# Query and output projections with their high and low parts in half precision, of weights times 16

## The chip, the core and the metric

The kernel runs on one core of one Trainium2 chip. The time is device microseconds of one execution. Five engines work side by side and wait for each other through semaphores: TensorE (PE in the profile; PEld is its weight load), VectorE (DVE), ScalarE (ACT), GpSimd (POOL) and SyncE (SP), which here issues the transfers.

## What is computed

Two cross-attentions follow each other over x (4 batches of 2048 rows of 512) with a context of 77 rows for each batch. 16 heads of 32 columns each.

```python
# layer 0
xn = layernorm(x, gamma_x, beta_x);  fn = layernorm(ctx, gamma_f, beta_f)
q, k, v = xn @ Wq, fn @ Wk, fn @ Wv              # per head: 32 columns
y = softmax(q k^T / sqrt(32)) v
x1 = x + y
# layer 1
Q, K, V = x1 @ Wq.T + bq, ctx @ Wk.T + bk, ctx @ Wv.T + bv
c = softmax(Q K^T / sqrt(32)) V
out = layernorm(c @ W_o.T + b_o + x1) * ln_gamma + ln_beta
```

## The kernel before

The rows go through in 16 blocks of 512. A block is 4 tiles (t = 0 to 3) of 128 rows, and for each of the two layers 8 units (u): a tile and half of the heads. A round has 16 steps, 8 of layer 0 and then 8 of layer 1; the round is a loop body that repeats from block 2 on, and a few rounds at both ends are written out. The order in which each engine works through a step is fixed in the code: there is no scheduler. Two blocks are in the pipe at once, layer 0 of one beside layer 1 of the one before.

A step of TensorE does, in this order: it turns (transposes) the exponentiated scores of this unit (turn_prob, 5 matmuls against the identity, L735), multiplies the turned probabilities of the last unit with the values (weigh_values, 15 matmuls, L753), makes the scores of a later unit (make_scores, 6 matmuls of 308 columns, L725), and then one or two items of the tables plan, plan_0, plan_16 and plan_17 (do_misc). An item is either a transposition of a tile, 4 matmuls at L691 (zT, xT, cT: of the normalised x, of x1, of the layer-1 context), or a projection of 12 matmuls of 512 columns: qa (query of layer 0, L597), qb (query of layer 1, L597), wo (output, L705). An item in the first column of the table runs midway, between the sixth and the seventh matmul of the projection beside it. A block has 12 projections and 12 transpositions.

Each projection multiplies 4 slices of 128 of the contraction, and each slice three times: high with high, high with low, low with high. High is the value rounded to the narrow kind; low is what is left of it. Before the change the projections' parts are of the 4-byte kind fp32r (F32R) on both sides; the scores and the values are already made from half-precision (F16) parts.

Around an item stand two instructions. take_high on ScalarE (L864 for qa and qb, which adds the bias; L866 for the transposed tiles) reads the bank of PSUM that TensorE filled and rounds it; take_low on VectorE (L1086, L1089) reads the bank again and subtracts the high part. For wo there is no high part: take_low adds the bank to x1b (L1080). The end of take_low frees the bank for the next item, which waits on it (do_misc, s_low). The bank misc serves nearly all items of the second column.

VectorE's step is: the maximum of the next unit's scores (find_top, L1109), the take_low of the first-column item, the subtraction of the maximum (L1117), the take_low of the second-column item, the low parts of the turned probabilities (L1124, in two pieces, around the reciprocal L1132), statistics (L1032 or L1094 with L1037 or L1099) in some steps, and the division of the heads by the denominator (L1146). ScalarE's is: take_high of the second column, the high parts of the turned probabilities (L907), the exponential of the next unit (L902), and then the rest.

Ahead of the rounds the weights are loaded, split by ScalarE (weights_high) and VectorE (weights_low), and the keys and values of both layers are made with the same three products (L597 into scores, L631) and placed by transfers (L394).

## Time and profile before

| | |
|---|---|
| time, median of 3 runs | 1290.0 us (1289.39 to 1291.47) |
| span of the profiled execution | 1289.3 us |
| mean granted TensorE clock | 0.985 |
| TensorE busy | 1191.2 us, 9968 matmuls |
| VectorE busy | 1083.5 us |
| ScalarE busy | 788.4 us |
| GpSimd busy | 481.4 us |

Matmuls are pipelined: a matmul's recorded duration runs from its start until its last column is out, and the next one starts long before that. What a matmul costs the stream is therefore the distance between two starts, and not its duration. In the chain of waits a piece such as "x12" shows the time that the stream took for 12 of them. Durations on VectorE and ScalarE overlap in the same way: L1117 is recorded with 0.80 us at 630.98, and the next instruction starts at 631.70.

### The profile page before, as it was taken

Reading aid. Unit: us, or ns where it says so; the run is one execution under the profiler, and the core shown is the slowest. Engines: PE = TensorE matmul, PEld = TensorE weight load, DVE = VectorE, ACT = ScalarE, POOL = GpSimd, SP = SyncE. Lnnn points to the kernel's source line nnn. Section 1 sums busy time; section 2 is a strip of 40 time slices with the busy share of each in tenths; the row PEclk is TensorE's granted clock in tenths of the full one; section 3 lists DMA queues with packets and bytes.
Section 4 is the critical chain, followed back from the end, with each engine's and each line's share of the span. In section 5 each row is a group of like instructions: output and inputs, shape, how many; then the busy total and the mean of one; then the engine's idle time right before and its main releaser. Section 6 shows DMA issues by size and latency. Waiting matters only on the chain.

```text
span 1289.3 us, 29725 instructions
## 1 busy us (share of the span) xinstructions
PE 1191.2 (92%) x9968; PEld 983.4 (76%) x9968; DVE 1083.5 (84%) x2371; ACT 788.4 (61%) x1407; POOL 481.4 (37%) x783
## 2 busy tenths in 40 slices
PE   5877899999999999999999999999999999999796
PEld 4656688787787878788787888788787878788674
DVE  5757888888888888888888888888888888888875
ACT  3345665757566666667566666766666666665542
POOL 5202313525262433526252433525252342515242
PEclk9979999999999999999999999999999999999998
DMA  6343010202011020202011020202011020100001
GB/s 211 70 92 125 22 53 18 83 9 81 16 50 39 24 73 16 81 8 73 24 41 49 24 73 8 89 8 73 16 41 56 16 81 9 59 9 26 9 17 42
DMA packets 53620, 61.88 MB, mean 48 GB/s; under 512 B 24085, under 2 KB 24597, under 8 KB 53577
## 3 DMA queue, kind: packets, MB, share of 16 engines
q1 hardware_dynamic: 53577, 61.31, 15.0%
q8 instruction: 27, 0.44, 0.1%
q14 instruction: 16, 0.13, 0.0%
HBM read 26.44 MB, written 16.78 MB: 34 GB/s over the span
## 4 chain that ended last, share of the span: by engine, by line
PE 68%; DVE 17%; issue 7%; ACT 3%; SPq 2%; DMA 2%; DVEq 0%; POOL 0%; POOLq 0%; ACTq 0%
PE misc L597 27%; PE misc L705 14%; PE scores L725 10%; PE turned L735 7%; PE heads_out L753 6%; DVE xT L1089 4%; DVE probT L1124 3%; DVE top L1109 3%; PE scores L691 3%; SPq L394 2%; DVE prob L1117 2%; ACT q_all L864 1%; DVE x L1146 1%; DMA xin<-xnew 1%; DVE rden L1132 1%
## 5 line engine op out<-in xcount | busy, mean ns | idle before, releaser
L597 PE MATMUL misc<-xT,w_q 128*128 128x512 f32 x1476 | 388.9, 408 | 11.3 <-DVE xT L1089 9.9
L597 PEld LDWEIGHTS misc<-xT,w_q 128*128 128x128 f32 x1476 | 268.7, 189 | 72.7 <-DVE xT L1089 14.7
L725 PE MATMUL scores<-k_now,q_all 128*128 128x308 f16 x1536 | 246.2, 297 | 23.5 <-DVE xT L1089 17.3
L907 ACT ACTIVATE probT<-turned 128x384 f16<-128x384 f32 (+1 forms) x512 | 194.3, 434 | 119.0 <-PE turned L735 118.6
L1124 DVE TENSOR_TENSOR probT<-turned,probT 128x384 f16<-128x384 f32 (+1 forms) x512 | 235.9, 461 | 4.1 <-ACT probT L907 4.0
L902 ACT ACTIVATE prob<-prob 128x616 f32<-128x616 f32 x256 | 184.9, 722 | 51.5 <-DVE prob L1117 51.0
L1117 DVE TENSOR_TENSOR prob<-scores,top 128x616 f32<-128x616 f32 x256 | 203.4, 795 | 12.4
L735 PE MATMUL turned<-ident,prob 128*128 128x128 f32 x1280 | 185.1, 276 | 25.0 <-DVE probT L1124 21.2
L705 PE MATMUL misc<-w_o,cT 128*128 128x512 f32 x756 | 201.8, 410 | 0.1
L1109 DVE TENSOR_REDUCE top<-scores 128x8 f32<-128x616 f32 x256 | 199.8, 781 | 1.2 <-PE scores L725 1.1
L735 PEld LDWEIGHTS turned<-ident,prob 128*128 128x128 f32 x1280 | 151.8, 141 | 60.3 <-DVE probT L1124 17.1
L753 PE MATMUL heads_out<-v_now,probT 128*128 128x66 f16 (+1 forms) x3840 | 184.5, 200 | 3.5 <-DVE zc L1146 2.7
L725 PEld LDWEIGHTS scores<-k_now,q_all 128*128 128x128 f16 x1536 | 132.7, 98 | 70.6 <-DVE xT L1089 20.3
L753 PEld LDWEIGHTS heads_out<-v_now,probT 128*128 128x128 f16 x3840 | 176.5, 98 | 8.5 <-DVE zc L1146 3.8
L864 ACT ACTIVATE q_all<-misc,cols 128x512 f16<-128x512 f32 x123 | 84.6, 688 | 155.9 <-PE misc L597 155.9
L530 POOL TENSOR_TENSOR x1b<-x,rows_bc 128x512 f32<-128x512 f32 x64 | 82.2, 1286 | 216.9 <-DVE zc L1080 216.9
L705 PEld LDWEIGHTS misc<-w_o,cT 128*128 128x128 f32 x756 | 137.4, 190 | 28.2 <-DVE cT L1089 0.5
L475 POOL TENSOR_TENSOR rstd<-mv,eps 128x1 f32<-128x1 f32 (+1 forms) x129 | 25.4, 197 | 353.9 <-DVE mv L1037 262.9
L1086 DVE SCALAR_TENSOR_TENSOR q_all<-misc,cols,q_all 128x512 f16<-128x512 f32 x123 | 92.3, 751 | 69.2 <-ACT q_all L864 65.4
L518 POOL TENSOR_TENSOR x<-x,xin 128x512 f32<-128x512 f32 x64 | 82.1, 1283 | 125.0 <-DVE x L1146 125.0
L539 POOL TENSOR_TENSOR zc<-zc,rows_bc 128x512 f32<-128x512 f32 x61 | 77.7, 1274 | 69.3 <-ACT zc L873 69.3
L866 ACT ACTIVATE cT<-scores 128x512 fp32r<-128x512 f32 x63 | 37.7, 598 | 94.1 <-PE scores L691 94.0
(117 smaller groups left out, 1402.8 us busy)
## 6 DMA issues: line engine op xcount, KB each, us to landing
xnew<-x SPq DMA_DIRECT2D x64, 256.0 KB, 2.7
xin<-xnew SPq DMA_DIRECT2D x64, 256.0 KB, 2.7
result<-zc SPq DMA_DIRECT2D x64, 256.0 KB, 2.0
x1b<-w_turned SPq DMA_DIRECT2D x2, 1024.0 KB, 8.6
x<-w_turned SPq DMA_DIRECT2D x1, 1024.0 KB, 6.7
x<-wk SPq DMA_DIRECT2D x1, 1024.0 KB, 8.2
x1b<-wv SPq DMA_DIRECT2D x1, 1024.0 KB, 5.3
x<-wq SPq DMA_DIRECT2D x1, 1024.0 KB, 5.4
```

The source lines that it names most:

```text
L597: mm = pe.matmul(dst, w[a][:, k, g * P:(g + 1) * P], act[b][:, k, :], start=(n == 0), stop=(n == 3 * KC - 1))
L705: mm = pe.matmul(bank, cT[i][:, k, t * P:(t + 1) * P], w_o[j][:, k, :], start=(n == 0), stop=(n == 3 * KC - 1))
L725: mm = pe.matmul(scores[:, half, g, 0:GK], q[i][:, 2 * half + g, t * P:(t + 1) * P], k_now[layer][:, j, 2 * half + g, :], start=(r == 0), ...
L735: mm = pe.transpose(turned[:, c // 3, c % 3 * P:(c % 3 + 1) * P], prob[u % 2][:, c * P:(c + 1) * P], ident[:])
L753: mm = pe.matmul(y[:, h0 * VW:h1 * VW], pt[i][u % 2][:, c * P:(c + 1) * P], vnow(layer, j, half, s, h1 - h0), start=(c == 0 and i == HI an ...
L864: act.activation(dst, src, ACT.Identity, bias=cols[:, bias_col[kind], t:t + 1]).then_inc(s_high, 1)
L902: act.activation(p, p, ACT.Exp).then_inc(s_exp, 1)
L907: act.activation(probT[HI][u % 2][:, a:z], turned[:, part, 0:z - a], ACT.Copy).then_inc(s_phigh, 1)
L1086: dve.scalar_tensor_tensor(dst, src, cols[:, bias_col[kind], t:t + 1], high, ALU.add, ALU.subtract).then_inc(s_low, 1)
L1109: dve.tensor_reduce(mx, s, AX.X, ALU.max).then_inc(s_top, 1)
L1117: dve.tensor_tensor(prob[u % 2][:, 0:UK].rearrange("p (g h c) -> p g h c", g=2, c=C), s, mx.unsqueeze(3).to_broadcast([P, 2, GH, C]), ALU. ...
L1124: dve.tensor_tensor(probT[LO][u % 2][:, a:z], turned[:, part, 0:z - a], probT[HI][u % 2][:, a:z], ALU.subtract).then_inc(s_plow, 1)
```

## The change

The six weight tiles w_q0, w_q1, w_o (each with a high and a low part) and the four transposed activation tiles xT and cT become half precision instead of fp32r. So do the tiles that share their memory: the context's parts fT and the layer key and value weights wk and wv. All weights are multiplied by 16 (UP16) when they are split, so that their low parts stay in the normal range of half precision. What was computed from them is 16 times larger and is scaled back where it is next read: the keys and values at L987, L1005 and L1008, the output projection at L1080, and the scores, whose queries stay 16 times larger with biases that are multiplied by 16 too, in the exponential (scale 1/16, L902). L974, L1005 and L1080 turn from a tensor_tensor into a scalar_tensor_tensor, L1008 from a copy into a tensor_scalar. Two small tensor_scalars of 4 columns are new on VectorE at the start, and weights_high waits for the count of s_bks to reach 4 where it waited for the columns' transfer. All other instructions, their order and their waits stay as they were.

```diff
@@ -22,7 +5,6 @@
 from concourse import mybir
 
 F32 = mybir.dt.float32
-F32R = mybir.dt.float32r
 F16 = mybir.dt.float16
 ALU = mybir.AluOpType
 ACT = mybir.ActivationFunctionType
@@ -74,6 +56,9 @@
     UP = CH * P
     VW = HD + 1
     EPS = 1e-5
+
+    UP16 = 16.0
+    DOWN16 = 1.0 / UP16
     SCALE = 1.0 / float(np.sqrt(np.float32(HD)))
     BC = B * C
 
@@ -213,9 +198,9 @@
         ident = sb("ident", [P, P])
         ones = sb("ones", [P, P])
 
-        w_q0 = [sb(f"w_q0_{i}", [P, KC, D], F32R) for i in range(2)]
-        w_q1 = [sb(f"w_q1_{i}", [P, KC, D], F32R) for i in range(2)]
-        w_o = [sb(f"w_o_{i}", [P, KC, D], F32R) for i in range(2)]
+        w_q0 = [sb(f"w_q0_{i}", [P, KC, D], F16) for i in range(2)]
+        w_q1 = [sb(f"w_q1_{i}", [P, KC, D], F16) for i in range(2)]
+        w_o = [sb(f"w_o_{i}", [P, KC, D], F16) for i in range(2)]
         k_all = [sb(f"k_all{l}", [P, B, 2, H // GH, C], F16) for l in range(2)]
         v_all = [sb(f"v_all{l}", [P, B, 2, 2 * SLOTS, VW], F16) for l in range(2)]
 
@@ -229,8 +214,8 @@
         zc = sb("zc", [P, TILES, D])
         x1 = sb("x1", [P, TILES, D])
         x1b = sb("x1b", [P, TILES, D])
-        xT = [sb(f"xT{i}", [P, KC, ROWS], F32R) for i in range(2)]
-        cT = [sb(f"cT{i}", [P, KC, ROWS], F32R) for i in range(2)]
+        xT = [sb(f"xT{i}", [P, KC, ROWS], F16) for i in range(2)]
+        cT = [sb(f"cT{i}", [P, KC, ROWS], F16) for i in range(2)]
         staging = B * 2 * H * VW
         q_all = sb("q_all", [P, 2 * KC * ROWS + max(2 * KC * ROWS, staging)], F16)
         qT = [[q_all[:, (2 * l + i) * KC * ROWS:(2 * l + i + 1) * KC * ROWS].rearrange("p (k r) -> p k r", k=KC)
@@ -799,9 +784,9 @@
                 if n in (2, 3, 5, 6):
                     act.wait_ge(s_kvmade, {2: KC, 3: 2 * KC, 5: 4 * KC, 6: 4 * KC}[n])
                 if scale is None:
-                    act.activation(high[:], raw[:], ACT.Copy).then_inc(s_whigh, 1)
-                    return
-                act.wait_ge(s_cols, 16 * 6)
+                    act.activation(high[:], raw[:], ACT.Copy, scale=UP16).then_inc(s_whigh, 1)
+                    return
+                act.wait_ge(s_bks, 4)
                 for k in range(KC):
                     ins = act.activation(high[:, k, :], raw[:, k, :], ACT.Copy, scale=cols[:, scale, k:k + 1])
                 ins.then_inc(s_whigh, 1)
@@ -899,7 +884,7 @@
             def exponent(layer, b, u):
                 act.wait_ge(s_sub, unit(layer, b, u))
                 p = prob[u % 2][:, 0:UK]
-                act.activation(p, p, ACT.Exp).then_inc(s_exp, 1)
+                act.activation(p, p, ACT.Exp, scale=DOWN16).then_inc(s_exp, 1)
 
             def prob_high(layer, b, u):
                 for part, (a, z) in enumerate(((0, 3 * P), (3 * P, UP))):
@@ -964,18 +949,18 @@
                 high, low = fT[LAYERS[q]]
                 dve.tensor_copy(high, fnT).then_inc(s_fsplit, 1)
                 dve.wait_ge(s_fsplit, 2 * q + 1)
-                dve.tensor_tensor(low, fnT, high.bitcast(F32), ALU.subtract).then_inc(s_fsplit, 1)
+                dve.tensor_tensor(low, fnT, high, ALU.subtract).then_inc(s_fsplit, 1)
 
             def weights_low(n):
                 _, scale, (high, low) = jobs[n]
                 raw = w_raw[RAW[n]]
                 dve.wait_ge(s_whigh, n + 1)
                 if scale is None:
-                    dve.tensor_tensor(low[:], raw[:], high[:].bitcast(F32), ALU.subtract).then_inc(s_wlow, 1)
+                    dve.scalar_tensor_tensor(low[:], raw[:], UP16, high[:], ALU.mult, ALU.subtract).then_inc(s_wlow, 1)
                     return
                 for k in range(KC):
                     ins = dve.scalar_tensor_tensor(low[:, k, :], raw[:, k, :], cols[:, scale, k:k + 1],
-                                                   high[:, k, :].bitcast(F32), ALU.mult, ALU.subtract)
+                                                   high[:, k, :], ALU.mult, ALU.subtract)
                 ins.then_inc(s_wlow, 1)
 
             def key_full(q, g):
@@ -984,7 +969,7 @@
                 dve.wait_ge(s_kvmade, 2 * KC * q + g + 1)
                 if n > 2:
                     dve.wait_ge(s_klow, n - 2)
-                dve.tensor_scalar(kf[g % 2], key_bank(g)[:, 0:BC], SCALE, cols[:, BKS if LAYERS[q] else ZERO, g:g + 1],
+                dve.tensor_scalar(kf[g % 2], key_bank(g)[:, 0:BC], SCALE * DOWN16, cols[:, BKS if LAYERS[q] else ZERO, g:g + 1],
                                   ALU.mult, ALU.add).then_inc(s_kfull, 1)
 
             def key_low(q, g):
@@ -1002,10 +987,11 @@
                     dve.wait_ge(s_vlow, n - 2)
                 if LAYERS[q]:
                     dve.wait_ge(s_rows, 16)
-                    dve.tensor_tensor(vf[b % 2][0:C, :], value_bank(b)[0:C, :], bv_bc[0:C, :],
-                                      ALU.add).then_inc(s_vfull, 1)
+                    dve.scalar_tensor_tensor(vf[b % 2][0:C, :], value_bank(b)[0:C, :], DOWN16, bv_bc[0:C, :],
+                                             ALU.mult, ALU.add).then_inc(s_vfull, 1)
                 else:
-                    dve.tensor_copy(vf[b % 2][0:C, :], value_bank(b)[0:C, :]).then_inc(s_vfull, 1)
+                    dve.tensor_scalar(vf[b % 2][0:C, :], value_bank(b)[0:C, :], DOWN16, None,
+                                      ALU.mult).then_inc(s_vfull, 1)
 
             def value_low(q, b):
                 n = B * q + b + 1
@@ -1050,7 +1036,9 @@
 
             dve.tensor_scalar(cols[:, BKS, :], cols[:, BK, :], SCALE, None, ALU.mult).then_inc(s_bks, 1)
             dve.memset(cols[:, ZERO, :], 0.0).then_inc(s_bks, 1)
-            dve.wait_ge(s_bks, 2)
+            dve.tensor_scalar(cols[:, GX, :], cols[:, GX, :], UP16, None, ALU.mult).then_inc(s_bks, 1)
+            dve.tensor_scalar(cols[:, BQ, :], cols[:, BQ, :], UP16, None, ALU.mult).then_inc(s_bks, 1)
+            dve.wait_ge(s_bks, 4)
             dve.wait_ge(s_fsplit, 2)
             for k in range(KC):
                 dve.wait_ge(s_cturn, k + 1)
@@ -1077,7 +1065,8 @@
                 if kind == "wo":
                     dve.wait_ge(s_misc, MISC.done(kind, t, b))
                     dve.wait_ge(s_x1b, b * TILES + (t + 1))
-                    dve.tensor_tensor(zc[:, t, :], bank_of(kind, t, b), x1b[:, t, :], ALU.add).then_inc(s_low, 1)
+                    dve.scalar_tensor_tensor(zc[:, t, :], bank_of(kind, t, b), DOWN16, x1b[:, t, :], ALU.mult,
+                                             ALU.add).then_inc(s_low, 1)
                     return
                 dve.wait_ge(s_high, SPLIT.done(kind, t, b))
                 dst, src = high_low(kind, t, b, LO)
@@ -1086,7 +1075,7 @@
                     dve.scalar_tensor_tensor(dst, src, cols[:, bias_col[kind], t:t + 1], high, ALU.add,
                                              ALU.subtract).then_inc(s_low, 1)
                 else:
-                    dve.tensor_tensor(dst, src, high.bitcast(F32), ALU.subtract).then_inc(s_low, 1)
+                    dve.tensor_tensor(dst, src, high, ALU.subtract).then_inc(s_low, 1)
 
             def last_stats(b, t):
 
@@ -1198,7 +1187,7 @@
                             second_part(b, t)
                         if isinstance(m, int) and m == -1 and layer == 1 and u == 0:
                             dve.wait_ge(s_bias0, KC)
-                            dve.tensor_copy(cols[:, BQ0, :], key_bank(1)[:, 0:KC]).then_inc(s_bq0, 1)
+                            dve.tensor_scalar(cols[:, BQ0, :], key_bank(1)[:, 0:KC], UP16, None, ALU.mult).then_inc(s_bq0, 1)
                             dve.wait_ge(s_bq0, 1)
 
                         if isinstance(m, int) and (m, layer, u) == (-1, 1, 1):
```

## Rows read from the trace of the kernel before

**Rows 1.** The page, part 1: busy time, share of the span, instructions.

```profile
PE 1191.2 (92%) x9968; PEld 983.4 (76%) x9968; DVE 1083.5 (84%) x2371; ACT 788.4 (61%) x1407; POOL 481.4 (37%) x783
```

**Rows 2.** The page, part 4: the chain that ended last, by engine and line.

```profile
PE 68%; DVE 17%; issue 7%; ACT 3%; SPq 2%; DMA 2%; DVEq 0%; POOL 0%; POOLq 0%; ACTq 0%
PE misc L597 27%; PE misc L705 14%; PE scores L725 10%; PE turned L735 7%; PE heads_out L753 6%; DVE xT L1089 4%; DVE probT L1124 3%; DVE top L1109 3%; PE scores L691 3%; SPq L394 2%; DVE prob L1117 2%; ACT q_all L864 1%; DVE x L1146 1%; DMA xin<-xnew 1%; DVE rden L1132 1%
```

**Rows 3.** The chain in order of time: start us, us, what.

```profile
660.08 0.79 PE scores L725 x6
660.87 2.81 PE misc L705 x12
663.67 0.55 PE turned L735 x5
664.22 0.55 PE heads_out L753 x15
...
665.56 2.79 PE misc L597 x12
```

**Rows 4.** Timeline of TensorE: start us, us, engine line op out<-in xcount.

```profile
15.81 4.37 PE L597 MATMUL scores<-xT,cT 128*128 128x308 f32 x30
...
606.28 0.96 PE L725 MATMUL scores<-k_now,q_all 128*128 128x308 f16 x6
```

**Rows 5.** Groups by form, TensorE: names, shapes, xcount | busy us, mean ns | idle before.

```profile
L597 PEld LDWEIGHTS misc<-xT,w_q 128*128 128x128 f32 x1476 | 268.7, 189 | 72.7 <-DVE xT L1089 14.7 <-DVE q_all L1086 1.7
L725 PE MATMUL scores<-k_now,q_all 128*128 128x308 f16 x1536 | 246.2, 297 | 23.5 <-DVE xT L1089 17.3 <-DVE q_all L1086 4.4 <-DVE cT L1089 0.7
...
L725 PEld LDWEIGHTS scores<-k_now,q_all 128*128 128x128 f16 x1536 | 132.7, 98 | 70.6 <-DVE xT L1089 20.3 <-issue 7.7 <-DVE q_all L1086 5.7
```

**Rows 6.** Groups by form, VectorE and ScalarE.

```profile
L1124 DVE TENSOR_TENSOR probT<-turned,probT 128x384 f16<-128x384 f32 x256 | 140.6, 549 | 4.1 <-ACT probT L907 4.0
...
L907 ACT ACTIVATE probT<-turned 128x384 f16<-128x384 f32 x256 | 124.2, 485 | 119.0 <-PE turned L735 118.6
...
L1086 DVE SCALAR_TENSOR_TENSOR q_all<-misc,cols,q_all 128x512 f16<-128x512 f32 x123 | 92.3, 751 | 69.2 <-ACT q_all L864 65.4
...
L1089 DVE TENSOR_TENSOR cT<-scores,cT 128x512 fp32r<-128x512 f32 x63 | 43.5, 691 | 51.9 <-ACT cT L866 51.9
L1080 DVE TENSOR_TENSOR zc<-misc,x1b 128x512 f32<-128x512 f32 x63 | 43.0, 682 | 4.3 <-PE misc L705 4.2
L866 ACT ACTIVATE cT<-scores 128x512 fp32r<-128x512 f32 x63 | 37.7, 598 | 94.1 <-PE scores L691 94.0
```

**Rows 7.** Timeline of VectorE, one round's middle; idle before in square brackets.

```profile
617.73 0.75 DVE L1086 SCALAR_TENSOR_TENSOR q_all<-misc,cols,q_all 128x512 f16<-128x512 f32 x1 [0.44 <-ACT q_all L864]
...
626.65 0.79 DVE L1117 TENSOR_TENSOR prob<-scores,top 128x616 f32<-128x616 f32 x1
627.52 0.75 DVE L1086 SCALAR_TENSOR_TENSOR q_all<-misc,cols,q_all 128x512 f16<-128x512 f32 x1
...
630.98 0.80 DVE L1117 TENSOR_TENSOR prob<-scores,top 128x616 f32<-128x616 f32 x1
631.70 0.68 DVE L1080 TENSOR_TENSOR zc<-misc,x1b 128x512 f32<-128x512 f32 x1
...
635.84 0.69 DVE L1089 TENSOR_TENSOR cT<-scores,cT 128x512 fp32r<-128x512 f32 x1 [0.83 <-ACT cT L866]
```

**Rows 8.** TensorE's timeline around the same wo projection.

```profile
628.38 3.07 PE L705 MATMUL misc<-w_o,cT 128*128 128x512 f32 x12
...
633.07 1.67 PE L597 MATMUL misc<-xT,w_q 128*128 128x512 f32 x6
```

**Rows 9.** Windows: us; PE, PEld, DVE, ACT, POOL busy; granted clock; DMA share, GB/s.

```profile
637.00:645.30 8.30, 6.93 (x88) 5.81 (x85) 8.20 (x18) 6.09 (x14) 2.53 (x2) 1.00 0.08 32
645.30:677.50 32.20, 32.20 (x254) 26.92 (x253) 27.42 (x63) 20.90 (x36) 19.04 (x28) 1.00 0.12 41
90.50:97.30 6.80, 5.47 (x35) 4.46 (x35) 5.97 (x13) 3.60 (x8) 1.12 (x4) 0.50 0.48 145
```

## The prediction

> **What bounds the kernel now.** I read the page's busy times first: TensorE is busy 92% of the span, VectorE 84% [rows 1]. Busy time of TensorE says little, because matmuls overlap, so the second view is the chain that ended last. 68% of it is TensorE and 17% VectorE, and the projections alone (L597 and L705 into the bank misc) are 27% and 14% of the span [rows 2]. The third view is that chain in order of time: in a step with a projection the stream of TensorE has no gap. Scores 0.79, projection 2.81, turning 0.55, heads 0.55 us, and the next scores follow at once [rows 3]. Twelve of the sixteen steps of a round look like this. The remaining ones, with transpositions only, are paced by VectorE (L1117, L1089 and the like on the chain [rows 3]): from 637.0 to 645.3 us VectorE is busy 8.20 of 8.30 us and TensorE 6.93; in the stretch behind it, 645.3 to 677.5 us, TensorE is busy all of 32.20 us and VectorE 27.42 [rows 9]. So the projections are on the path, and anything that shortens their matmuls shortens the run, as long as VectorE keeps up.
>
> **The projections' matmuls.** There are 192 projections (12 a block, 16 blocks) of 12 matmuls, 2304 in all. The change takes none away. What it can change is the distance between two of them. Now that is (2.81 + 2.79) / 24 = 0.2333 us for 512 columns [rows 3]. 41% of 1289.3 us is 528.6 us, or 2266 matmuls at that distance [rows 2], so practically all lie on the chain.
>
> No half-precision matmul of 512 columns runs before the change, but both kinds run at 308. The six of the scores take 0.79 us in the chain [rows 3], 0.1317 us each. In the 4-byte kind, 30 of the key projections take 4.37 us; less the last one's tail (297 ns of duration less one distance; the half-precision group has this duration [rows 5]) this is (4.37 - 0.30) / 29 = 0.140 us each [rows 4]. The granted clock here is the 2.4 GHz level, at which 308 columns are 0.128 us and 512 are 0.2133. The 4-byte kind lies 9% over this at both sizes (0.140 against 0.128, 0.2333 against 0.2133), as if each column cost more; half precision lies 3 ns over. For half precision at 512 I take 0.2133 + 0.003 = 0.2163 us, a saving of 0.017 us. The bounds: all of the excess goes, 0.020 us; or half precision is slow in proportion, 0.1317 x 512 / 308 = 0.219, a saving of 0.0144. Times 2266: 38.5 us, between 32.6 and 45.3.
>
> TensorE: Matmul & The Clock Gate of the Trainium skill (back-to-back issue gap) gives N / 2.4 + 2.5 ns at the full clock whatever the size. The half-precision scores agree (131.7 against 130.8 ns) and the 4-byte rows do not (233.3 against 215.8). By the rule the saving would be 17.5 ns each, 39.7 us.
>
> **The weight loads.** A load's record is 189 ns in the 4-byte kind and 98 ns in half precision [rows 5]. Behind a running stream both are hidden: at 308 columns the 4-byte stream keeps 0.140 us, far under 0.2333 with the same loads, so the load is not what spaces the 512-column matmuls. It shows only where a projection starts after a wait, which happens about once a round (17 waits of L597's loads for xT, 14.7 us in all [rows 5]). Up to 0.09 us each makes 1.5 us; I count 1 us.
>
> **VectorE and ScalarE.** The take_low of a transposed tile changes its output from fp32r to half precision. L1124 already writes half precision from the same two kinds of input: 549 ns at 384 columns. 128 columns more at the 0.96 per ns that a step from 256 to 512 shows in such rows would be 682, against 691 now [rows 6]. ScalarE's high part: 485 ns at 384 against 598 at 512 in the old kind [rows 6]; the difference of 113 ns for 128 columns is what the columns cost. Both: no change, within 10 ns. L1080 becomes a scalar_tensor_tensor. The nearest such row is L1086, 751 ns against 682 [rows 6], so up to 0.07 us each, four a block; with a constant instead of a column it may be less, down to nothing. 64 times 0.07 are 4.5 us of VectorE's time. What covers them: L1080 starts at 631.70 and ends at 632.38, and the next projection, which waits for its bank, starts at 633.07 [rows 7, 8]. That is 0.69 us of slack; after the change the projection comes 0.20 us earlier and L1080 ends 0.07 us later, so 0.4 us are left. I cost it at nothing. Only the last one of the run is bare: 0.07 us. The scale in the exponential and in ScalarE's copies are operands of instructions that run anyway.
>
> **Does VectorE keep up?** After the change a projection step is 0.20 us shorter (12 x 0.017). In the step ending at 617.73 VectorE sits idle for 0.44 us before L1086 [rows 7], so 0.24 are left. The tightest step has a transposition midway: L1117 starts at 626.65, and L1086 at 627.52 [rows 7]. Where nothing holds it back the next instruction follows L1117 after 0.72 us (630.98 to 631.70 in another step), so 0.15 us are idle. Transposition and L1117 keep their distance, and only the six matmuls behind the transposition are shorter, by 0.10 us. So 0.05 us are left. After the wo step VectorE finds 0.83 us of idle time before 635.84 [rows 7], which takes up what it is behind. In the whole stretch of 32.20 us VectorE has 4.8 us idle [rows 9]; eight projections take 1.6 of them. So I expect that it keeps up everywhere, with little to spare.
>
> **The head and the tail.** Until about 95 us the chain is the loads, the split and the placing transfers (SPq and DMA, 4% together [rows 2]). Some 20 four-byte matmuls on it save under half a microsecond, the scalar_tensor_tensors of the weights cost 0.07 us each. I count nothing.
>
> **The sum.** 38.5 + 1 = 39.5 us. The profiled span is 1289.3 us and the median of the runs 1290.0, so 0.7 us lie around it. 1290.0 - 39.5 = 1250.5 us.
>
> **Rivals.**
> *The array does the same work in both kinds, and the 9% are the width of a row.* If the distance at 512 columns comes from writing the whole 2 KB of a PSUM bank, half precision gains nothing and the time is 1290 us, less perhaps 1 us. Against it: the 4-byte kind shows the same 9% at 308 columns, where half precision doesn't. The 308-column rows disagree with it as far as the distance goes.
>
> *VectorE takes over in the steps with wo.* It runs through without idle time from 627.52 to 632.34, and starts L1080 at 631.70, 0.25 us after the projection's last matmul is out (628.38 + 3.07 = 631.45) [rows 7, 8]. If it can't make up for this, the four wo steps of a block gain nothing and pay 0.07 us: 64 x (0.204 + 0.07) = 17.5 us, so 1268 us. Against it stand the 0.83 us of idle time in the next step.
>
> *The clock falls in the stretch that VectorE paces.* The slower side. From 90.5 to 97.3 us TensorE, busy 5.47 of 6.80 us, ran at the granted clock 0.50, that is 1.2 GHz [rows 9]; from 637.0 to 645.3, busy 6.93 of 8.30, it kept 2.4 GHz. Both are close to 80%. Half precision takes no work from that stretch itself but makes TensorE finish what lies around it earlier. A fall of 6.8 us costs 3.4 us of TensorE's work, in 14 rounds 48 us: 1250.5 + 48 = 1298 us. From 39.5 / 14 = 2.8 us a round on, the change loses. Against it: the stretch holds no projection, so its mixture of work and gaps is the same as before.
>
> **Chances.** My forecast 0.83, with its own range of 1243 to 1257 us (the bounds of the distance, 32.6 and 45.3 us, and a microsecond on both sides); VectorE taking over 0.08; no gain 0.05; clock 0.04. The range that should hold the time 8 times in 10: 1243 to 1261, which takes in part of the second case. A difference of 0.2% (2.6 us) is about what a measurement of this kernel can tell. Faster 0.92, within it 0.04, slower 0.04.
>
> **What would show it.** The chain after should have 12 projection matmuls in about 2.60 us, in place of 2.80, and a round of 70.5 in place of 73.05 us; six scores still 0.79. L1080 near 0.75 us and no wait of TensorE for zc L1080. L1089 and L866 unchanged within 10 ns. The granted clock 1.00 between 140 and 1264 us. The prediction is wrong if the 12 matmuls take 2.8 us, or if they take 2.6 and the round stays over 71.5 us; then new idle time of TensorE will name the wait.

## The result, and the profile after

| | before | after |
|---|---|---|
| time, median | 1289.7 us (1289.27 to 1291.47, 4 runs) | 1250.0 us (1249.69 to 1250.88, 4 runs) |
| ratio to before, 95% interval | | 0.9694 (0.968 to 0.9708) |
| span of the profiled execution | 1289.3 us | 1248.3 us |

39.7 us faster, where 39.5 were forecast. In what follows L582, L690 and L710 are the lines that were L597, L705 and L725 (the projections qa and qb, the projection wo, the scores); L1068 was L1080, L1075 was L1086, L1078 was L1089, L1106 was L1117, L1113 was L1124. The kernels of the experiments have a few lines more or less, so their numbers differ by 1 to 6: L583, L586 and L599 are also the projections qa and qb.

The page's busy times and the shares of its chain that ended last, after the change:

```profile
PE 1147.0 (92%) x9968; PEld 780.4 (63%) x9968; DVE 1080.9 (87%) x2373; ACT 788.5 (63%) x1407; POOL 477.9 (38%) x783
...
PE misc L582 25%; PE misc L690 13%; PE scores L710 11%; PE turned L720 7%; PE heads_out L738 7%; DVE xT L1078 4%; DVE probT L1113 3%; PE scores L676 3%; DVE top L1098 3%; SPq L379 2%; DVE prob L1106 2%; DVE x L1135 1%; ACT probT L892 1%; DMA xin<-xnew 1%; DVE rden L1121 1%
```

Against [rows 1, 2]: TensorE's share is 92% both times, so it says nothing of what was gained. The projections' part of the chain fell from 41% of 1289.3 us to 38% of 1248.3 us, that is from 529 to 474 us (each of these is a sum of two whole per cents, good to some 13 us either way). VectorE has the same work in a shorter span. The weight loads' busy time fell by 203 us, five times as much as the run: they lie beside the matmuls, and nearly all of that is covered.

The chain of waits after the change, in order of time (start us, us, what), from the end of the stretch that VectorE paces into the next one:

```profile
594.09 0.69 DVE xT L1078
...
594.92 2.75 PE misc L582 x12
597.67 0.55 PE turned L720 x5
598.21 0.55 PE heads_out L738 x15
598.76 0.79 PE scores L710 x6
599.55 2.59 PE misc L582 x12
...
608.94 2.59 PE misc L690 x12
...
616.42 0.79 DVE prob L1106
```

Set against [rows 3], the only pieces that changed are those of the projections: 2.59 us for 12 matmuls in place of 2.79 and 2.81. Scores, turning and heads are what they were. The same part of the chain before the change, for the projection that starts after the wait for xT:

```profile
613.93 3.04 PE misc L597 x12
...
618.85 2.79 PE misc L597 x12
```

Behind the wait the twelve went from 3.04 to 2.75 us, 0.29 less, where a projection in mid-stream gained 0.20. The other 0.09 us is what the record of a weight load lost (189 to 98 ns, [rows 5] and below), and nothing hides the first load there.

One whole round of the changed kernel, from the first projection behind that wait to the same place a round later, and the page's rows of the forms that the forecast spoke of. The window's columns are us; PE, PEld, DVE, ACT, POOL busy; granted clock; DMA share; GB/s:

```profile
594.92:665.42 70.50, 68.08 (x608) 46.83 (x609) 63.94 (x145) 47.39 (x87) 28.90 (x48) 1.00 0.13 45
```

```profile
L582 PE MATMUL misc<-xT,w_q 128*128 128x512 f16 x1476 | 345.4, 379 | 11.4 <-DVE xT L1078 9.9 <-DVE q_all L1075 1.5
...
L690 PE MATMUL misc<-w_o,cT 128*128 128x512 f16 x756 | 180.8, 383 | 0.2 <-DVE cT L1078 0.2
L582 PEld LDWEIGHTS misc<-xT,w_q 128*128 128x128 f16 x1476 | 142.8, 98 | 159.5 <-DVE xT L1078 14.7 <-DVE q_all L1075 1.7
...
L1075 DVE SCALAR_TENSOR_TENSOR q_all<-misc,cols,q_all 128x512 f16<-128x512 f32 x123 | 92.3, 751 | 43.6 <-ACT q_all L849 41.9
...
L1078 DVE TENSOR_TENSOR cT<-scores,cT 128x512 f16<-128x512 f32 x63 | 43.5, 691 | 42.2 <-ACT cT L851 42.2
L1068 DVE SCALAR_TENSOR_TENSOR zc<-misc,x1b 128x512 f32<-128x512 f32 x63 | 43.0, 682 | 4.3 <-PE misc L690 4.2
L851 ACT ACTIVATE cT<-scores 128x512 f16<-128x512 f32 x63 | 37.6, 597 | 87.6 <-PE scores L676 87.5
```

The same window before the change:

```profile
613.93:687.01 73.08, 70.66 (x609) 58.81 (x609) 64.08 (x145) 47.40 (x87) 29.08 (x48) 1.00 0.13 43
```

A round is 73.08 us before and 70.50 after. TensorE is without work for 73.08 - 70.66 = 2.42 us of it before and 70.50 - 68.08 = 2.42 us after: no wait came and none went. All of the 2.58 us lies inside the stream: 144 matmuls by 0.0175 us are 2.52, and the first load is 0.09. The waits of L582's loads for xT come to 14.7 us in all, as before ([rows 5]).

### The profile page after: what moved, and what is told of

The parts are those of the page before. It is cut to its first block, busy times and chain, and to the rows that moved or that the text cites. A ratio compares the mean times of both kernels' runs of the same rounds, so it can differ in the third digit from the quotient of the medians.

```text
span 1248.3 us, 29727 instructions
## 1 busy us (share of the span) xinstructions
PE 1147.0 (92%) x9968; PEld 780.4 (63%) x9968; DVE 1080.9 (87%) x2373; ACT 788.5 (63%) x1407; POOL 477.9 (38%) x783
## 4 chain that ended last, share of the span: by engine, by line
PE 66%; DVE 16%; issue 7%; ACT 3%; SPq 2%; DMA 2%; DVEq 0%; POOL 0%; POOLq 0%; ACTq 0%
PE misc L582 25%; PE misc L690 13%; PE scores L710 11%; PE turned L720 7%; PE heads_out L738 7%; DVE xT L1078 4%; DVE probT L1113 3%; PE scores L676 3%; DVE top L1098 3%; SPq L379 2%; DVE prob L1106 2%; DVE x L1135 1%; ACT probT L892 1%; DMA xin<-xnew 1%; DVE rden L1121 1%
## 5 line engine op out<-in xcount | busy, mean ns | idle before, releaser
L582 PE MATMUL misc<-xT,w_q 128*128 128x512 f16 x1476 | 345.4, 379 | 11.4 <-DVE xT L1078 9.9
L710 PE MATMUL scores<-k_now,q_all 128*128 128x308 f16 x1536 | 247.3, 297 | 26.7 <-DVE xT L1078 17.4
L582 PEld LDWEIGHTS misc<-xT,w_q 128*128 128x128 f16 x1476 | 142.8, 98 | 159.5 <-DVE xT L1078 14.7
L1113 DVE TENSOR_TENSOR probT<-turned,probT 128x384 f16<-128x384 f32 (+1 forms) x512 | 235.5, 460 | 3.8 <-ACT probT L892 3.8
L1106 DVE TENSOR_TENSOR prob<-scores,top 128x616 f32<-128x616 f32 x256 | 203.4, 794 | 12.4
L690 PE MATMUL misc<-w_o,cT 128*128 128x512 f16 x756 | 180.8, 383 | 0.2 <-DVE cT L1078 0.2
L710 PEld LDWEIGHTS scores<-k_now,q_all 128*128 128x128 f16 x1536 | 133.3, 98 | 74.0 <-DVE xT L1078 20.4
L1075 DVE SCALAR_TENSOR_TENSOR q_all<-misc,cols,q_all 128x512 f16<-128x512 f32 x123 | 92.3, 751 | 43.6 <-ACT q_all L849 41.9
L690 PEld LDWEIGHTS misc<-w_o,cT 128*128 128x128 f16 x756 | 74.4, 99 | 74.0 <-issue 2.6
L879 ACT ACTIVATE k_now<-k_all 32x616 f16 (+1 forms) x128 | 91.8, 717 | 2.3
```

The source lines that it names most:

```text
L582: mm = pe.matmul(dst, w[a][:, k, g * P:(g + 1) * P], act[b][:, k, :], start=(n == 0), stop=(n == 3 * KC - 1))
L690: mm = pe.matmul(bank, cT[i][:, k, t * P:(t + 1) * P], w_o[j][:, k, :], start=(n == 0), stop=(n == 3 * KC - 1))
L710: mm = pe.matmul(scores[:, half, g, 0:GK], q[i][:, 2 * half + g, t * P:(t + 1) * P], k_now[layer][:, j, 2 * half + g, :], start=(r == 0), ...
L879: act.activation(k_now[layer][r, :, :, part * C:(part + 1) * C], src[r], ACT.Copy)\
L1075: dve.scalar_tensor_tensor(dst, src, cols[:, bias_col[kind], t:t + 1], high, ALU.add, ALU.subtract).then_inc(s_low, 1)
L1106: dve.tensor_tensor(prob[u % 2][:, 0:UK].rearrange("p (g h c) -> p g h c", g=2, c=C), s, mx.unsqueeze(3).to_broadcast([P, 2, GH, C]), ALU. ...
```

## Experiments

**The scalings without the narrow kind.** The tiles are fp32r again, everything else is as after the change. One line of the edit is shown; w_q1, w_o, xT and cT change alike, and where VectorE reads a high part the old bitcast is back.

```diff
-        w_q0 = [sb(f"w_q0_{i}", [P, KC, D], F16) for i in range(2)]
+        w_q0 = [sb(f"w_q0_{i}", [P, KC, D], F32R) for i in range(2)]
...
```

> The kernel after, with the projections' weight and activation tiles in the 4-byte kind again; the factor 16 and every instruction that came with it stay. Theory (the whole gain is the distance between two projection matmuls): 1290 us, within 1.5 us of the kernel before, 12 matmuls in about 2.80 us. Rival (the changed forms of instructions, or the order of values, carry part of it, or cost something that the narrow kind makes good): if the scalar_tensor_tensor for the output projection costs 0.07 us on the path in 64 places, 1294 us; if the forms bring a part of the gain, under 1287 us.

Measured: 1288.5 us (1285.84 to 1291.75, 10 runs) beside 1289.9, ratio 0.999 (0.998 to 0.9999). Its groups by form:

```profile
L583 PE MATMUL misc<-xT,w_q 128*128 128x512 f32 x1476 | 388.3, 407 | 11.3 <-DVE xT L1079 9.9 <-DVE q_all L1076 1.5
...
L1069 DVE SCALAR_TENSOR_TENSOR zc<-misc,x1b 128x512 f32<-128x512 f32 x63 | 43.0, 682 | 4.3 <-PE misc L691 4.2
```

Everything but the kind is worth next to nothing: a gain of 1.5 us, 2.6 at the far end of its interval. The scalar_tensor_tensor with a constant takes the 682 ns of the tensor_tensor it replaced [rows 6].

**Only the projections qa and qb narrow.** w_o and cT stay fp32r; the key and value weights, which shared their memory, have narrow tiles of their own. Two lines of the edit:

```diff
-        w_o = [sb(f"w_o_{i}", [P, KC, D], F16) for i in range(2)]
+        w_o = [sb(f"w_o_{i}", [P, KC, D], F32R) for i in range(2)]
...
-        cT = [sb(f"cT{i}", [P, KC, ROWS], F16) for i in range(2)]
+        cT = [sb(f"cT{i}", [P, KC, ROWS], F32R) for i in range(2)]
```

> The kernel after, with the output projection alone (w_o and cT) in the 4-byte kind; the first key and value weights get tiles of their own so that they stay in half precision. Theory: 64 of 192 projections lose 12 x 17.3 ns, 13.3 us, so 1263.3 us (1262 to 1265). Rival 'VectorE takes over in the steps with wo' (these four steps a round gained nothing in the kernel after): 1250 us, no difference to the kernel after, since they would be paced by VectorE either way.

Measured: 1263.2 us (1262.36 to 1263.73, 4 runs), ratio 0.9791 (0.9774 to 0.9807), as expected. Its chain has both kinds side by side, qa and qb (L583) narrow and wo (L691) wide:

```profile
605.40 2.59 PE misc L583 x12
...
614.78 2.80 PE misc L691 x12
```

The wo projections alone are worth 13.1 us, and 768 matmuls by 0.0175 us are 13.4. So the wo steps give all that they hold; by the rival that VectorE takes over in them, this kernel would have had the time of the full change.

**Each matmul of 512 columns of the projections cut into two of 256, in the kernel before.** Bank, bytes and columns stay. The matmul's size changes, and with it the number of weight loads, which doubles: each half loads its weights again. The sum is no longer whole, since both halves of the first product carry the start flag (my reading, not shown); the kernel serves for its times alone. The edit in qa and qb, that in wo is alike:

```diff
-                    mm = pe.matmul(dst, w[a][:, k, g * P:(g + 1) * P], act[b][:, k, :],
...
+                    wide = act is xT
+                    for c0, c1 in ((0, 256), (256, 512)) if wide else ((0, BC),):
+                        mm = pe.matmul(dst[:, c0:c1], w[a][:, k, g * P:(g + 1) * P], act[b][:, k, c0:c1],
...
```

> The kernel before (4-byte kind), with each projection matmul of 512 columns cut into two of 256 columns, so 24 a projection and twice the weight loads. Theory (the 4-byte moving operand costs more per column: 512 take 233.3, 308 take 140 ns, so 0.455 ns a column): 24 x 0.1166 = 2.80 us a projection, no change, 1290 us. Rival (writing a whole bank of 512 columns costs 20 ns): 24 x 0.1095 = 2.63 us, and about 1250 us. Third case (the 4-byte weight load, 109 ns apart in the transpositions, adds to each matmul): well over 3 us a projection and over 1320 us.

Measured once: 1299.6 us, beside 1289.9. I had expected no change, and 2.80 us for a projection. Its chain in order of time:

```profile
621.35 2.87 PE misc L599 x24
```

24 halves take 2.87 us, 0.1196 each. Two make 0.239, against 0.2333 for the whole. Were the excess the price of a full bank's width, two halves would have taken 2 x 0.1092 (256 columns at 2.4 GHz are 0.1067 us, and half precision lies 2.5 ns over its columns, 0.2158 against 0.2133). This run alone can't rule out that the doubled loads ate such a gain. The 308 columns can: they fill 1232 of a bank's 2048 bytes and show the same 9%, at 0.140 us, where the halves show that the loads allow 0.1196. So the bank's width is refuted, by the two together.

Columns alone, at 0.455 ns each, give 0.1401 us at 308 and 0.2330 at 512, where 0.140 and 0.2333 were measured, but 0.1165 at 256. The halves lie 3 ns over that, which is the miss of my expectation. Whether these 3 ns belong to the matmul or to the second load isn't shown.

**How far VectorE keeps up: fewer products.** From the changed kernel one, two or four of the twelve products of each projection are left out (the text of each run says which).

The edit in wo, with one product left out; `out` is (6, 12) and (3, 6, 9, 12) in the others, and qa and qb have the same lines:

```diff
+                    out = (12,)
...
+                            if n in out:
+                                continue
```

> The kernel after, with one of the twelve products of every projection in the rounds left out (the last low-high one), so part of the computation is missing. It takes 0.216 us from each projection, a little more than the change itself did. Theory (idle time of VectorE left after the change: about 0.2 us in a plain step, 0.06 us in one with a transposition midway): most of it is still gained, 192 x 0.216 = 41.5 us at full, and I expect 70 to 90% of it: 1213 to 1221 us. Rival (VectorE bounds the round from here on): under a third of it, over 1237 us.

> The same with two products of each projection left out (the last low-high one of either half). Full gain would be 83 us. Theory: the second step gains less than the first, since the idle time in plain steps is used up: 1185 to 1200 us; with the run of eight matmuls at 1165.7 us the curve then bends between eleven and eight. Rival (no bend; TensorE paces the round all the way to ten): 1167 us.

> The kernel after, with the low-high product of each slice left out of every projection in the rounds, 8 matmuls in place of 12, so part of the computation is missing. If TensorE still bounded every projection step, 192 x 4 x 0.216 = 166 us would go: 1084 us. Theory: VectorE has 0.2 us of idle time in a plain step and 0.05 us in one with a transposition midway, and paces the rest; with 64 us of VectorE's work in a round, and its own waits, the round can't go much below 65 to 67 us from 70.5: 1165 to 1200 us. Rival (VectorE's idle time is only slack that it makes for itself, and it could go faster): near 1100 us.

The three kernels' windows of a round, first eleven products:

```profile
578.79:646.83 68.04, 65.51 (x597) 45.44 (x597) 63.62 (x145) 47.27 (x87) 28.87 (x48) 1.00 0.14 46
```

ten:

```profile
565.12:631.55 66.43, 63.61 (x584) 43.80 (x585) 63.23 (x145) 47.75 (x86) 28.97 (x48) 1.00 0.14 47
```

and eight:

```profile
561.14:626.95 65.81, 60.01 (x561) 41.33 (x561) 63.16 (x145) 48.45 (x87) 28.90 (x48) 1.00 0.14 48
```

| products | time, us | ratio (95%) | round, us | TensorE without work in it | VectorE busy in it |
|---|---|---|---|---|---|
| 12 | 1250.0 | 0.9694 | 70.50 | 2.42 | 91% |
| 11 | 1209.6 | 0.937 (0.9353 to 0.9386) | 68.04 | 2.53 | 94% |
| 10 | 1180.5 | 0.9145 (0.913 to 0.916) | 66.43 | 2.82 | 95% |
| 8 | 1165.7 | 0.904 (0.9025 to 0.9055) | 65.81 | 5.80 | 96% |

A product in all projections is 192 x 0.2158 = 41.4 us. The first one left out brings 40.5 us (98%), the second 29.0 (70%), the next two together 14.9 (18% of 82.9). These are differences of medians from different chips, on which the kernel before differed by up to 1.7 us. The rounds say the same more finely: 2.46 of the 2.59 us that a product holds in a round (95%), then 1.61 (62%), then 0.62 of 5.18 (12%). Eleven (expected 1213 to 1221) and ten (1185 to 1200) missed on the better side: I had VectorE's slack too small. Eight came out at the lower end of 1165 to 1200. VectorE's timeline around the start of a wo step in the kernel with eleven (start us, us, engine, line, operation; L1081 is take_low of a query projection, L1074 that of wo, L1084 that of a transposed tile) has no idle time:

```profile
620.70 0.79 DVE L1112 TENSOR_TENSOR prob<-scores,top 128x616 f32<-128x616 f32 x1
621.40 0.74 DVE L1081 SCALAR_TENSOR_TENSOR q_all<-misc,cols,q_all 128x512 f16<-128x512 f32 x1
622.06 0.55 DVE L1119 TENSOR_TENSOR probT<-turned,probT 128x384 f16<-128x384 f32 x1
```

and TensorE's, beside it, has no wait either:

```profile
621.44 0.95 PE L716 MATMUL scores<-k_now,q_all 128*128 128x308 f16 x6
622.23 2.54 PE L697 MATMUL misc<-w_o,cT 128*128 128x512 f16 x11
```

L1081 ends at 622.14, and the projection that writes into the bank it frees starts at 622.23, after the turning, the heads and the scores of its step. That distance is VectorE's reserve. It may run without a pause for some steps, and fall behind, before anybody waits; here 0.09 us of it are left. At ten products it is used up. TensorE's waits (what waits, releaser: us in all, times, longest), first after the change:

```profile
PEld misc L582 <- DVE xT L1078: 14.7, 17, 2.1
...
PEld misc L582 <- DVE q_all L1075: 1.7, 2, 1.1
```

with ten products:

```profile
PEld misc L586 <- DVE xT L1084: 14.7, 17, 2.1
PEld misc L586 <- DVE q_all L1081: 14.0, 51, 1.1
```

and with eight:

```profile
PEld misc L586 <- DVE q_all L1081: 38.4, 57, 1.1
PEld misc L586 <- DVE zc L1074: 22.6, 41, 0.6
```

The wait for a bank that take_low (q_all) frees goes from 2 times to 51 and 57, and with eight products the one for zc has come up to 41. With eleven it is still 2 times and 1.7 us. This is the rival that the prediction called "VectorE takes over": it is real, but it begins only with the second product left out.

**A buffer for zT, and its transpositions spread.** VectorE paces two stretches of a round, in which three steps hold two transpositions each and no projection. zT gets tiles of its own in the memory that the narrow kind freed, and the table takes one transposition out of each stretch (zT0 and xT0) and puts it into a step with a projection; in the second kernel only those of zT move.

```diff
-            (0, 4): (None, "qb1"), (0, 5): (None, "qb2"), (0, 6): (None, "qb3"), (0, 7): ("zT0", "zT1"),
-            (1, 0): ("zT2", "zT3"), (1, 1): (None, "qa0"), (1, 2): (None, "qa1"), (1, 3): ("cT0", "qa2"),
-            (1, 4): (None, "wo0"), (1, 5): ("cT1", "qa3"), (1, 6): ("xT0", "xT1"), (1, 7): ("xT2", None)}
+            (0, 4): (None, "qb1"), (0, 5): (None, "qb2"), (0, 6): ("zT0", "qb3"), (0, 7): ("zT1", "zT2"),
+            (1, 0): ("zT3", None), (1, 1): (None, "qa0"), (1, 2): (None, "qa1"), (1, 3): ("cT0", "qa2"),
+            (1, 4): ("xT0", "wo0"), (1, 5): ("cT1", "qa3"), (1, 6): ("xT1", None), (1, 7): ("xT2", None)}
...
+        zT = [sb(f"zT{i}", [P, KC, ROWS], F16) for i in range(2)]
```

> The kernel after, with a buffer of its own for the turned normalised x (zT), in the memory that half precision sets free, so that the transpositions can start before the query projection of the other layer has read xT. In the table, zT0 moves beside qb3, xT0 beside wo0, and the three steps with two transpositions each keep fewer: zT1 and zT2, then zT3 alone, xT1 alone, xT2 alone. Theory (two stretches of a round are paced by VectorE, about 7 us each, with 0.6 us of VectorE's work for a transposition): two transpositions leave them, 1.2 us a round or 19 us in all, less what VectorE lacks in the steps that take them in: 1231 us, between 1228 and 1240. Rival (VectorE has no idle time worth the name left in the projection steps: what it is relieved of in one place holds TensorE up in the other): 1250 us, no gain.

> The same with the zT part of it alone (zT0 beside qb3, zT1 and zT2 together, zT3 alone; the xT items stay where they were). Theory: one transposition leaves a stretch that VectorE paces, 0.6 us a round: 1240 us, halfway between the kernel after and the run with both parts. Rival: no gain, 1250 us.

Measured: 1246.5 us (1244.73 to 1249.22, 5 runs, ratio 0.9659, 0.9642 to 0.9677) and 1248.3 us (1247.96 to 1250.36, 4 runs, 0.9675, 0.9658 to 0.9693). Both expectations missed: 1231 and 1240 us were expected, 19 us of the first and half of that of the second. The timeline of TensorE in the first:

```profile
591.16 0.77 PE L721 MATMUL turned<-ident,prob 128*128 128x128 f32 x5 [0.77 <-DVE probT L1114]
...
592.79 0.96 PE L711 MATMUL scores<-k_now,q_all 128*128 128x308 f16 x6 [0.32 <-DVE zT L1079]
...
608.74 0.60 PE L677 MATMUL scores<-ident,x 128*128 128x128 f32 x4
609.18 1.46 PE L691 MATMUL misc<-w_o,cT 128*128 128x512 f16 x6
```

and its window of a round:

```profile
592.79:663.07 70.28, 68.00 (x608) 46.97 (x609) 64.02 (x145) 47.91 (x86) 28.96 (x49) 1.00 0.14 45
```

Where the moved transposition went, between the halves of wo0, nobody waits for VectorE, but it takes TensorE 609.18 - 608.74 = 0.44 us, in a step where TensorE is the one that everything waits for; and where it left, 0.77 and 0.32 us of waiting stay. A round is TensorE's work and its time without work. The work can't fall by moving it (68.00 and 68.08 us), and the time without it only fell from 2.42 to 2.28 us; the 19 us expected needed 1.2 us less of it. The first kernel does beat the change, by some 3 us: 0.22 us in each round, and its interval (0.9642 to 0.9677) ends just below those of the changed kernel (0.968 to 0.9708, and 0.9678 to 0.9704 when it was run again below), though the two never ran side by side. For the second kernel the intervals overlap, and a gain isn't shown.

**The second spread, and the changed kernel once more.** zT's part is as in the last two kernels; xT's transpositions are spread over more steps in two ways, of which the first is

```diff
-            (1, 4): (None, "wo0"), (1, 5): ("cT1", "qa3"), (1, 6): ("xT0", "xT1"), (1, 7): ("xT2", None)}
+            (1, 4): ("xT0", "wo0"), (1, 5): ("cT1", "xT1"), (1, 6): (None, "qa3"), (1, 7): ("xT2", None)}
```

and the second has (1, 4): (None, "wo0"), (1, 5): ("cT1", "xT0"), (1, 6): ("xT1", "qa3").

> The kernel after with its own buffer for zT, and a table that sets apart two steps without a projection: xT0 beside wo0, cT1 and xT1 in one step without a projection, then qa3 alone, then xT2 alone. The own_buffer run gained only 0.22 us a round, since a transposition that leaves a stretch paced by VectorE costs TensorE 0.44 us where it goes. Theory (VectorE may run late without holding TensorE up, as the runs with fewer products showed, so a step that VectorE paces costs nothing when a projection step stands behind it): the second stretch, which holds TensorE up for 0.2 + 0.7 + 0.4 us a round before, shrinks to the wait for qa3, 0.2 to 0.5 us; 0.8 us a round, 1236 us (1230 to 1243). Rival (the scores of the next unit wait for qa3 just as long as the stretch was): 1246 to 1252 us.

> The same idea with other places: wo0 alone, cT1 and xT0 in a step without a projection, xT1 midway in qa3, xT2 alone. Here the transposition inside qa3 delays the end of qa3 by 0.44 us, but stands beside TensorE's own work. Theory: as own_spread2, within 5 us of it. Rival: the wait for qa3 grows by the transposition, 1246 us and more.

> The kernel after, unchanged, on the chip on which the two new tables run, so that they can be compared with it directly. 1250 us, ratio 0.969 to the kernel before.

Measured: 1259.0 us (1257.01 to 1259.87, 5 runs, 0.976, 0.9747 to 0.9773), 1254.0 (1253.5 to 1254.92, 4 runs, 0.9724, 0.9709 to 0.9738), and the changed kernel 1249.7 (1248.18 to 1251.78, 5 runs, 0.9691, 0.9678 to 0.9704). Slower than the change by 9 and 4 us, where 1236 us, a gain of 14, was expected. TensorE's timeline in the slower of them:

```profile
620.04 0.96 PE L711 MATMUL scores<-k_now,q_all 128*128 128x308 f16 x6 [0.59 <-DVE cT L1079]
...
621.35 2.76 PE L583 MATMUL misc<-zT,w_q 128*128 128x512 f16 x12 [0.34 <-DVE xT L1079]
...
625.75 0.96 PE L711 MATMUL scores<-k_now,q_all 128*128 128x308 f16 x6 [0.54 <-DVE q_all L1076]
...
628.56 0.96 PE L711 MATMUL scores<-k_now,q_all 128*128 128x308 f16 x6 [0.32 <-DVE xT L1079]
```

These are 1.79 us of waits, where the changed kernel has 1.38 in the same stretch (0.21, 0.74 and 0.43). Its window of a round:

```profile
597.60:668.69 71.09, 68.03 (x608) 46.95 (x608) 64.11 (x145) 47.70 (x86) 28.95 (x49) 1.00 0.14 44
```

TensorE is without work for 3.06 us of it, against 2.42 in the changed kernel, and 14 rounds by 0.64 are the 9 us. An item in either column brings VectorE 0.6 to 0.7 us; spreading the items makes more steps in which it is late, instead of a few. The waits are shown; that this is why they come in these steps is my reading of the table.

## Why the prediction was right

**The projections' matmuls** (38.5 us forecast). Right in kind and nearly in size: 2.59 / 12 = 0.2158 us against 0.2163 forecast. I had taken half a nanosecond too much because I added the 3 ns of the scores, a number rounded from pieces of six. With 0.0175 us saved, the 2304 matmuls give 40.3 us. The Trainium skill's rule in TensorE: Matmul & The Clock Gate (back-to-back issue gap), N / 2.4 + 2.5 ns, which the page gives for a matmul by itself, gives an estimate of 215.8 ns for 512 columns. The trace agrees with it for half precision (2.59 / 12); for fp32r it is 17.5 ns short of what the projections take on average at the full clock, in every run here. For a sustained stream of 512 columns the same section of the Trainium skill gives 131 ns, and the streams here, at 215.8, don't agree with that.

**The weight loads** (1 us). 0.09 us behind a wait, as the chain pieces of 3.04 and 2.75 us show; if it is the same behind all 17, about 1.5 us, the upper end of what was priced.

**L1080** (up to 0.07 us each, counted nothing). It was nothing without any cover: 682 ns before and after. The cover was there too: in the changed kernel L1068 ends 0.58 us before the next projection starts (643.85 and 644.43), where the prediction left 0.4.

**Does VectorE keep up?** Yes, but the working was too narrow. It read the slack from VectorE's idle time in front of an instruction (0.24, 0.05 us); the runs with eleven and ten products show that what counts is the distance to the consumer, and that another 0.21 us a step was to be had nearly for nothing. At eleven products the 0.05 us of the midway step were overrun, and TensorE waited only 0.11 us more in a round (2.53 against 2.42). A small slip in the same working: the 32.20 us of [rows 9] hold seven projections, not eight, which take 1.4 of VectorE's 4.8 us.

**What was to be seen.** The round of 70.5 us came out at 70.50. L1078 and L851 are unchanged to 1 ns, and no wait of TensorE for zc L1068 is there. The granted clock is 1.00 over the round, and from 140 to 1198 us; the mean over the run is 0.984, 0.985 before.

**The sum's frame.** One term was taken wrongly. I put 0.7 us around the profiled span, the difference between 1289.3 us and the median of other executions. The profiled execution after the change took 1250.17 us, its span 1248.3: 1.9 us lie around it, and it will have been so before (span 1289.3, execution near 1291.5, since 2.1 to 2.3 us lie around the span in the other executions of that kernel). Span against span the change brought 41.0 us, median against median 39.7, and 40.3 when the changed kernel was run again; the terms as measured add up to 40.3 + 1.5 = 41.8. So the mechanism and its size are right, but that 39.5 meets 39.7 to 0.2 us is luck: the sum of the terms was too small by 2.3 us, and two medians of few runs happen to lie closer together than the spans. The prediction also named L1117 and L1089 as pieces of the chain of [rows 3], where they don't stand; [rows 2] has them (2% and 4%). The slope of 0.96 per ns stands in no row that it showed; 256 and 512 columns at 411 ns (L1146) and 682 ns (L1080) give it, but L1124's own step from 256 to 384 columns, 373 to 549 ns, doesn't.

**The rivals.** The bank's width: refuted by the 308 columns and the halves together. The same work in both kinds: one pass for each was the prediction's conclusion from its page, and distances that are 8% and not a factor apart fit it, but they are not equal. The clock: no fall in the round. VectorE: refuted at twelve products, by the run with wo in the 4-byte kind.

**Open.** Whether the 4-byte moving or the 4-byte stationary operand costs the time. Both were changed together in every kernel here; one of each kind wasn't tried. That the excess over 2.4 GHz goes from 12 ns at 308 moving columns to 20 at 512, with the same 128x128 stationary tile, speaks for the moving one; that it is 13 at 256 doesn't. Nor is it known why the 4-byte distance isn't one number (below).

## What to carry to other kernels

Where a stream of matmuls is the chain itself, its price is the distance between starts; read it from the chain of waits, at two sizes, and a few ns a matmul times thousands is the forecast. Before a change of kind or size on TensorE, ask of each engine beside it not how long it is idle but when its result is first wanted. And work moved away from an engine that is late costs full price on the engine that isn't: count what the moved item takes from TensorE before counting what it gives VectorE.

## What the runs showed of the hardware

The excess of the 4-byte kind belongs to the upper of the two clock levels. TensorE's timeline of the kernel before, read over two windows, while the granted clock was 0.50 (1.2 GHz):

```profile
71.89 1.62 PE L597 MATMUL misc<-xT,w_q 128*128 128x512 f32 x3 [1.72 <-DVE xT L1089]
...
71.89 4.18 PE L597 MATMUL misc<-xT,w_q 128*128 128x512 f32 x9 [1.72 <-DVE xT L1089]
```

```profile
72.00:75.50 3.50, 3.50 (x9) 2.73 (x10) 1.77 (x1) 1.70 (x1) 0.00 (x0) 0.50 0.39 35
```

Six matmuls more take 4.18 - 1.62 = 2.56 us, 0.4267 each, which is 512 columns at 1.2 GHz and nothing more; at 2.4 GHz they take 0.2333, 9% over theirs. The changed kernel, in half precision and at the granted clock 0.50 again, takes 2.75 - 1.04 = 1.71 us for four, 0.4275 each:

```profile
1227.78 1.04 PE L690 MATMUL misc<-w_o,cT 128*128 128x512 f16 x2
...
1227.78 2.75 PE L690 MATMUL misc<-w_o,cT 128*128 128x512 f16 x6
```

So a stream that runs at the lower clock gains nothing from this change.

At the upper level the 4-byte distance isn't one number either. The value projections of the two layers, same shape and same granted clock of 1.00, before the change:

```profile
32.33 2.88 PE L631 MATMUL misc<-w_o,xT 128*77 128x512 f32 x12
...
56.83 2.96 PE L631 MATMUL misc<-w_o,w_q 128*77 128x512 f32 x12
```

and after it:

```profile
30.54 2.75 PE L616 MATMUL misc<-w_o,xT 128*77 128x512 f16 x12
...
54.38 2.75 PE L616 MATMUL misc<-w_o,w_q 128*77 128x512 f16 x12
```

The two differ by 0.08 us over 11 distances, 7 ns each, in the 4-byte kind and not at all in half precision. So the 0.2333 is an average, and what moves it (the tiles read, or the transfers beside, whose share is 0.00 in the first stretch and 0.51 in the second) isn't shown.

Nor had I expected that a constant operand in a scalar_tensor_tensor costs nothing (682 ns) where a column of scalars has 751 ns (L1075; that it writes half precision is not the reason, for L1078 does so too, in 681 to 691 ns).
